# A recommender tower on one core: four tables read unsplit in the first half, and a tile's dots in two parts

## What was changed

- The order of ONE_HOT changes, so that four of the five tables behind the first five (WHOLE) have 1000 rows and are read unsplit in half 0: one fp32 product of the staged table with the one-hot matrix. They are staged in `flat`, `h1T`, `w2_sb` and `w1_sb`, and split only while half 1 is read.
- The tenth table, `w2` and `w1` are loaded later, behind one-hot indices (ids) of half 1; ids are loaded for six more steps ahead of the dense values.
- ScalarE's relative ids fall away: the one-hot matrices of half 0 are built like the others. ScalarE splits three tables ahead, and three tables are read before the first quad.
- The dots of a tile are taken in two parts of 64 samples, behind the first and third quad.
- At the end, layer 1 of tile 14 stands between the two parts of the last dots, and layer 1 of tile 15 goes to two banks, each with a ReLU of its own.

```diff
-ONE_HOT = (4, 13, 18, 19, 21, 22, 23, 5, 6, 8)
+ONE_HOT = (4, 13, 5, 6, 18, 19, 21, 22, 23, 8)
...
+    WHOLE = RAWS
...
-        cuts = [GROUPS32 * i // 4 for i in range(5)]
-        dots = [("dots", t - 1, a, b) for a, b in zip(cuts, cuts[1:])] if t > 0 else []
+        dots = []
+        if t > 0:
+            dots = [[("dots", t - 1, 0, GROUPS32 // 2)], [], [("dots", t - 1, GROUPS32 // 2, GROUPS32)]]
...
         if t == T - 1:
-            after[QUADS - 2] += [("layer2", t - 3), ("ring", t - 1), ("flat", t - 1), ("layer2", t - 2),
-                                 ("layer1", t - 1)]
+            after[QUADS - 2] += [("layer2", t - 3), ("ring", t - 1), ("flat", t - 1)]
+            after[QUADS - 1] += [("layer2", t - 2)]
...
             if t == 0:
-                out += mine
+                out += hots[len(hots) * (q + 1) // (QUADS + 1) if q else 0:len(hots) * (q + 2) // (QUADS + 1)]
...
-    END = [("dots", T - 1, 0, GROUPS32), ("layer2", T - 2), ("ring", T - 1), ("flat", T - 1), ("layer1", T - 1),
-           ("layer2", T - 1)]
+    END = [("dots", T - 1, 0, GROUPS32 // 2), ("layer1", T - 2), ("dots", T - 1, GROUPS32 // 2, GROUPS32),
+           ("layer2", T - 2), ("ring", T - 1), ("flat", T - 1), ("layer1", T - 1), ("layer2", T - 1)]
...
+    EARLY = len(HOT0) + IDS
+    SPLIT_AT = {len(HOT0) + 1 + i: WHOLE + i for i in range(O - 1 - WHOLE)}
+    SPLIT_AT[len(HOT0) + O - 3] = O - 1
...
+            if o >= WHOLE:
+                home = (flat, h1T, w2_sb, w1_sb, w1_sb)[o - WHOLE]
+                return home[a:b, :, :].rearrange("p i j -> p (i j)")[:, 0:CH[o] * D]
...
-            for o in range(O):
+            for o in range(O - 1):
                 load_table(o)
-                if o < len(HOT0):
-                    load_ids(o)
+                load_ids(o)
...
+            for n in range(len(HOT0), EARLY):
+                load_ids(n)
             sp.dma_start(dense_sb[:, :, :], dense).then_inc(dense_loaded, 16)
-            sp.dma_start(w1_sb[0:KR, :, :], w1).then_inc(weights_loaded, 16)
-            sp.dma_start(w2_sb[:, :, :], w2.rearrange("(k p) n -> p k n", p=P)).then_inc(weights_loaded, 16)
...
-            for n in range(len(HOT0), len(HOTS)):
+            for n in range(EARLY, len(HOTS)):
                 load_ids(n)
+                if n == EARLY + 2:
+                    load_table(O - 1)
+
+                    sp.dma_start(w2_sb[:, :, :], w2.rearrange("(k p) n -> p k n", p=P)).then_inc(weights_loaded, 16)
+                elif n == EARLY + 6:
+                    sp.wait_ge(low_ready, O)
+                    sp.dma_start(w1_sb[0:KR, :, :], w1).then_inc(weights_loaded, 16)
...
+                whole = h == 0 and o >= WHOLE
+                if whole:
+                    pe.wait_ge(staged[o], 32)
...
+                        if whole:
+                            mm = pe.matmul(out[:, 0:HN], raw(o, 0, ROWS)[:, chunk * D:(chunk + 1) * D],
+                                           one_hot[0:ROWS, k % SLOTS, c, :].bitcast(F32),
+                                           start=(chunk == 0), stop=(chunk == CH[o] - 1))
+                            continue
...
+            def last_layer1():
...
+                for c in range(C1):
+                    out = (h1_ps, flat_ps)[c // 2]
...
-            for o in range(O):
-                split_low(o)
-                if o < len(HOT0):
-                    build(o)
+            for o in range(len(HOT0)):
+                if o < WHOLE:
+                    split_low(o)
+                build(o)
             for kind, *of in ORDER:
+                if kind == "hot" and READ["hot", of[0], of[1]] in SPLIT_AT:
+                    split_low(SPLIT_AT[READ["hot", of[0], of[1]]])
```

More of the change, by code:

```diff
@@ L131, in plan @@
             if t == 0:
-                out += mine
+                out += hots[len(hots) * (q + 1) // (QUADS + 1) if q else 0:len(hots) * (q + 2) // (QUADS + 1)]
             out.append(("quad", t, q))
-            out += dots[q:q + 1]
+            out += dots[q] if q < len(dots) else []
             out += after[q]
@@ L175, in dlrm_tower @@
         row_of = sb("row_of", [P, len(KINDS), max(CH)])
-        minus_row = sb("minus_row", [P, len(KINDS)])
         embT = sb("embT", [P, TB, TILE, PITCH])
@@ L193, in raw @@
         def raw(o, a, b):
-            return raw_space[a:b, o % RAWS * RAW:o % RAWS * RAW + CH[o] * D]
+            if o >= WHOLE:
+                home = (flat, h1T, w2_sb, w1_sb, w1_sb)[o - WHOLE]
+                return home[a:b, :, :].rearrange("p i j -> p (i j)")[:, 0:CH[o] * D]
+            return raw_space[a:b, o * RAW:o * RAW + CH[o] * D]
         embT_ps = [ps(f"embT_ps{i}", [P, 512]) for i in range(BANKS)]
@@ L220, in dlrm_tower @@
         staged = [sem(f"staged{o}") for o in range(O)]
-        ids_relative = sem("ids_relative")
         high_ready = sem("high_ready")
@@ L264, in load_table @@
             def load_table(o):
-                if o >= RAWS:
-                    sp.wait_ge(low_ready, o - RAWS + 1)
+                if o == O - 1:
+                    sp.wait_ge(hot_used, BEFORE[len(HOT0)])
+                    sp.wait_ge(low_ready, o)
                 rows = tables[ONE_HOT[o]].rearrange("(p c) d -> p (c d)", p=ROWS)
@@ L322, in read_table @@
                 out = bank_of(("hot", h, o))
-                if h == FIRST[o]:
+                whole = h == 0 and o >= WHOLE
+                if whole:
+                    pe.wait_ge(staged[o], 32)
+                elif h == FIRST[o] or h == 1 and o >= WHOLE:
                     pe.wait_ge(low_ready, o + 1)
@@ L388, in layer1 @@
                 mm.then_inc(h1_summed, 1)
+            def last_layer1():
+                pe.wait_ge(flatT_ready, T)
+                pe.wait_ge(h1_ready, T - 1)
+                for c in range(C1):
+                    out = (h1_ps, flat_ps)[c // 2]
+                    for k in range(KC):
+                        mm = pe.matmul(out[:, c % 2 * TILE:(c % 2 + 1) * TILE], w1_sb[0:KR, k, c * P:(c + 1) * P],
+                                       flatT[0:KR, k, (T - 1) % HT * TILE:((T - 1) % HT + 1) * TILE],
+                                       start=(k == 0), stop=(k == KC - 1))
+                    if c % 2:
+                        mm.then_inc(h1_summed, 1)
             def layer2(t):
@@ L394, in layer2 @@
                 for k in range(C1):
+                    if t == T - 1 and k == C1 // 2:
+                        pe.wait_ge(h1_ready, T + 1)
                     mm = pe.matmul(h2_ps[:, :], h1T[:, k, t % HT * TILE:(t % HT + 1) * TILE], w2_sb[:, k, :],
@@ L408, in _ @@
                     turn_flat(*of)
+                elif kind == "layer1" and of[0] == T - 1:
+                    last_layer1()
                 elif kind == "layer1":
@@ L428, in build @@
                 of = ids[0:ROWS, n % IDS, :]
[L429 to L432, removed]
+                dve.wait_ge(ids_loaded[n % IDS], 16 * (n // IDS + 1))
                 for i in range(GROUPS[o]):
@@ L438, in build @@
                         chunk = i * GROUP + c
[L439 to L444, removed]
+                        done = dve.tensor_scalar(one_hot[0:ROWS, k % SLOTS, c, :], of,
+                                                 row_of[0:ROWS, KINDS.index(CH[o]), chunk:chunk + 1], None,
+                                                 ALU.is_equal)
                     done.then_inc(hot_built, 1)
@@ L469, in fill_flat @@
                     dve.wait_ge(pairs_ready, t)
+                else:
+                    dve.wait_ge(low_ready, WHOLE + 1)
                 dve.transpose(flat[:, 0:FEATS, :], by_column(0, FEATS)).then_inc(flat_filled, 1)
@@ L480, in _ @@
             dve.wait_ge(rows_ready, len(KINDS))
-            for i in range(len(KINDS)):
-                dve.tensor_scalar(minus_row[:, i:i + 1], row_of[:, i, 0:1], -1.0, None, ALU.mult).then_inc(rows_ready, 1)
-            for o in range(O):
-                split_low(o)
-                if o < len(HOT0):
-                    build(o)
+            for o in range(len(HOT0)):
+                if o < WHOLE:
+                    split_low(o)
+                build(o)
             for kind, *of in ORDER:
+                if kind == "hot" and READ["hot", of[0], of[1]] in SPLIT_AT:
+                    split_low(SPLIT_AT[READ["hot", of[0], of[1]]])
                 if kind == "hot" and READ["hot", of[0], of[1]] + LOOK >= len(HOT0):
@@ L505, in split_high @@
                          raw(o, 0, ROWS).rearrange("p (c d) -> p c d", d=D)).then_inc(high_ready, 1)
[L507 to L514, removed]
             def copy_hot(h, o):
@@ L518, in copy_hot @@
                 if h == 1:
-                    act.wait_ge(low_ready, O)
+                    act.wait_ge(low_ready, WHOLE)
                 elif h > 1:
@@ L549, in relu1 @@
                 act.wait_ge(h1_summed, n + 1)
-                if n >= T - HT:
+                if n == T - 1:
+                    at = n % HT * TILE
+                    half = C1 // 2
```

(20 more changed lines are left out.)

## What the kernel has to compute

```python
e = jnp.stack([tbl_0[ids[:, 0]], ..., tbl_26[ids[:, 26]]], axis=1)     # (2048, 27, 128)
dot = jnp.einsum('bnd,bmd->bnm', e, e)                                 # 27 x 27 per sample
z = dot.reshape(2048, 27 * 27)[:, tri_indices]                         # 351 pairs
h = jnp.concatenate([z, dense_ctx], axis=1)                            # 367
h = jnp.maximum(h @ W_top1 + b_top1, 0.0)                              # 512
h = jnp.maximum(h @ W_top2 + b_top2, 0.0)                              # 256
y = h @ W_top3                                                         # 1
```

## Baseline

| what | value |
|---|---|
| median of 3 runs | 387.62 us (386.62 to 387.89) |
| profiled execution, its own time | 386.98 us |
| its span in the profile | 385.0 us |
| TensorE busy (PE) | 340.0 us, 88% |
| VectorE busy (DVE) | 247.7 us, 64% |
| ScalarE busy (ACT) | 165.4 us, 43% |
| GpSimd busy (POOL) | 269.8 us, 70% |
| TensorE busy from 0 to 60 us | 32.3 us |
| TensorE busy from 102 to 340 us | 229.6 us |
| split table reads, L331 | 1296 instructions, 187.3 us busy |
| layer 2, L395 (two instructions for one fp32 product of 256 columns) | 128 instructions, 33.0 us busy |
| mean granted TensorE clock | 0.982 |

### Its profile

How to read it: one execution, slowest core, us unless ns; L and a number is a source line. 1 busy time by engine, 2 the same in 40 slices (tenths; PEclk the granted TensorE clock), 3 DMA queues, 4 the chain that set the end, 5 groups by cost and what they waited for, 6 DMA issues and landing times.

```text
span 385.0 us, 13940 instructions
## 1 busy us (share of the span) xinstructions
PE 340.0 (88%) x6065; PEld 305.4 (79%) x6065; DVE 247.7 (64%) x762; ACT 165.4 (43%) x224; POOL 269.8 (70%) x288
## 2 busy tenths in 40 slices
PE   1577539999989999999999999999999999999975
PEld 1566539898979888888989898898889898998754
DVE  4399647986486946685577938685468938680321
ACT  3377505544453444534453444425443534425311
POOL 6777777777777777777777777777777777777000
PEclk9999959999999999999999999999999999999989
DMA  7999965334433332433333443433332432222000
GB/s 186 233 221 214 213 168 128 88 92 84 84 84 77 85 91 74 94 78 83 84 87 77 97 78 79 91 77 83 85 92 69 97 79 69 58 52 56 15 3 1
DMA packets 22924, 36.65 MB, mean 95 GB/s; under 512 B 6240, under 2 KB 17008, under 8 KB 22864
## 3 DMA queue, kind: packets, MB, share of 16 engines
q0 software_dynamic: 8960, 18.37, 21.1%
q1 hardware_dynamic: 13904, 17.39, 19.1%
HBM read 35.73 MB, written 0.01 MB: 93 GB/s over the span
## 4 chain that ended last, share of the span: by engine, by line
PE 68%; DMA 9%; ACT 6%; issue 6%; DVE 5%; POOL 4%; POOLq 0%; ACTq 0%
PE embT_ps L331 34%; PE h_ps L386 10%; PE gram_ps L357 10%; PE h_ps L395 7%; DMA ids<-in_ids_hot 5%; PE embT_ps L341 5%; POOL emb L308 4%; DMA emb<-in_tbl,idx 3%; DVE one_hot L443 3%; ACT embT L525 3%; PE flat_ps L369 2%; ACT pairs L541 2%; ACT embT L533 1%; DVE flat L470 1%; DVE flat L471 1%
## 5 line engine op out<-in xcount | busy, mean ns | idle before, releaser
L308 POOL DMA_INDIRECT emb<-in_tbl,idx x280 | 269.0, 961 | 86.4 <-issue 83.0
L331 PE MATMUL embT_ps<-one_hot,tbl 125*128 125x256 f32 x1296 | 187.3, 297 | 27.2 <-DVE one_hot L441 14.1
L443 DVE TENSOR_SCALAR one_hot<-ids,row_of 125x256 fp32r<-125x256 int32 x572 | 179.1, 386 | 49.1 <-PE embT_ps L331 41.8
L331 PEld LDWEIGHTS embT_ps<-one_hot,tbl 125*128 125x128 f32 x1296 | 168.2, 195 | 37.7 <-issue 21.0
L525 ACT COPY embT<-embT_ps 128x256 f32<-128x256 f32 x76 | 51.7, 681 | 152.3 <-PE embT_ps L331 152.3
L533 ACT COPY embT<-embT_ps 128x512 f32<-128x512 f32 (+2 forms) x80 | 90.1, 1129 | 4.6 <-PE embT_ps L341 4.6
L357 PEld LDWEIGHTS gram_ps<-embT 128*27 128x27 f32 x4096 | 43.4, 104 | 20.1 <-issue 11.0
L357 PE MATMUL gram_ps<-embT 128*27 128x27 f32 x4096 | 52.0, 192 | 7.1 <-ACT embT L525 2.6
L341 PE MATMUL embT_ps<-ident,emb 128*128 128x128 f32 x280 | 44.1, 275 | 4.1 <-DMA emb<-in_tbl,idx 3.9
L386 PE MATMUL h_ps<-flatT,w_sb 126*128 126x256 f32 (+1 forms) x216 | 45.8, 363 | 0.6 <-ACT flatT L545 0.6
L386 PEld LDWEIGHTS h_ps<-flatT,w_sb 126*128 126x128 f32 x216 | 36.4, 190 | 5.2 <-ACT flatT L545 1.0
(11 more groups left out here) (24 smaller groups left out, 44.5 us busy)
## 6 DMA issues: line engine op xcount, KB each, us to landing
ids<-in_ids_hot SPq DMA_DIRECT2D x76, 128.0 KB
emb<-in_tbl,idx POOLq DMA_INDIRECT x280, 2.9
embT<-in_tbl SPq DMA_DIRECT2D x7, 448.0 KB
embT<-in_tbl SPq DMA_DIRECT2D x3, 560.0 KB
w_sb<-in_W_ring SPq DMA_DIRECT2D x1, 756.0 KB
w_sb<-in_W_top SPq DMA_DIRECT2D x1, 512.0 KB
embT<-in_tbl SPq DMA_DIRECT2D x7, 52.0 KB
idx<-in_idx_rows SPq DMA_DIRECT2D x1, 202.5 KB, 7.9
```

The lines of the kernel that those rows point to most:

```text
L308: pool.indirect_dma_start(emb[:, t % EB, s, :], None, tables[f][:, :], bass.IndirectOffsetOnAxis(ap=idx[:, t, f:f + 1], axis=0),).then_inc ...
L331: mm = pe.matmul(out[:, 0:HN], tbl[0:ROWS, part, AT[o] + chunk, :], one_hot[0:ROWS, k % SLOTS, c, :], start=(chunk == 0 and part == 0), st ...
L443: done = dve.tensor_scalar(columns, of, row_of[0:ROWS, KINDS.index(CH[o]), chunk:chunk + 1], None, ALU.is_equal)
```

## Timing with the edit

New time over old: 0.9903, so faster.

The changed kernel took 384.06 us (median of 12 runs, 382.77 to 385.54) and the kernel before 387.56 us in the same comparison (12 runs). The ratio is 0.9903, with a 95% interval of 0.9879 to 0.9928: 3.5 us faster. The profiled execution has a span of 381.5 us against 385.0 us.

A forecast was written before the change was run, and what follows sets the result against it. The prediction took GpSimd's gathers and their issue to bound the kernel, with the start's gain mostly lost. Tail savings of 1.2, 1.0, 0.6, 0.6 and 1.0 us summed to 4.4 us, giving 383.2 us, range 380.5 to 386.3.

The forecast's parts named there:

- GpSimd's gathers set the end: Whole kernel: 280 gathers, 269.0 us busy plus 83.0 us issue, fill 352 us without waiting; TensorE only keeps up.
- the start's gain is lost: Start of the kernel: TensorE begins tile 1 near 46 us, but the lead mostly becomes longer waits for gathers.
- VectorE's postponed splits: Tiles 1 and 2: five splits move there, where VectorE may take back half of the lead.
- the unsplit reads: Table reads at the start: about 0.5 us a chunk against 0.3, some 7 us for 32 chunks, while TensorE idles.
- The sum of the end: Tail behind the last gathers: shorter by 1.2, 1.0, 0.6, 0.6 and 1.0 us, in sum 4.4 us.
- the issue gap: Inside the last dots: a 2.00 us gap that may come again or not, counted half, 1.0 us.
- last layer 1, its ReLU, last layer 2: End of the last tile: its ReLU is halved and hidden, saving 0.6 us.
- The first term: Behind the last tile's fourth quad: tile 14's dots (0.70 us) and some 0.5 us of triangle wait go, 1.2 us.
- The second: Last dots: layer 1 of tile 14 between them and the quad's copy hidden, 1.0 us; half the issue gap, 1.0 us.
- The third term: Last turn: layer 2 of tile 14, which took 3.16 us, no longer holds it up, saving 0.6 us.
- The feared slower ending: Last tile: extra VectorE splits and the late tenth table make TensorE some 6 us late, 389.5 us; slower had chance 0.07.

## Review

### Why the prediction was right, and where its terms were off

**The main cause.** The kernel became 3.5 us faster because the work of TensorE behind the last gathers became 5.1 us shorter (from 27.7 to 22.6 us between the fourth quad of the last tile and the end), while that quad, which begins when its gathers have landed, came 1.6 us later in the profile (358.9 against 357.3 us). The new end and the two-part dots, put into the old kernel without the new start, took 384.15 us against 387.33 (0.9923, interval 0.9898 to 0.9948), the whole change 384.06 against 387.56 (0.9903, 0.9879 to 0.9928).

**That GpSimd's gathers set the end: right.** The 280 gathers and their issue filled 352 us before and 354 us after. With 56 of them left out the old kernel took 382.1 us and the changed one 368.0 us. Where the gathers bind is seen in the starts of TensorE's quads, in us:

| kernel | first quad of tile 4 | of tile 8 | of tile 14 | fourth quad of tile 15 | end of span |
|---|---|---|---|---|---|
| before | 109.4 | 195.4 | 325.1 | 357.3 | 385.0 |
| before, 56 gathers left out | 107.1 | 193.3 | 322.9 | 353.2 | 381.0 |
| whole change | 108.2 | 191.0 | 323.2 | 358.9 | 381.5 |
| whole change, 56 gathers left out | 108.4 | 190.8 | 315.4 | 344.3 | 367.1 |

A gather and its issue take 1.25 us and a tile needs 17.5 of them on average, which is 21.9 us a tile. From tile 8 to tile 14 the changed kernel took 22.0 us a tile, the pace of the gathers; with 56 of them left out it took 20.8 us. The kernel before took 21.6 us a tile in this stretch with all gathers and without the 56: TensorE set its pace, and the gathers held it only in the last two tiles.

**What the prediction did not see: the two-part dots ahead of the end.** It counted them only behind the fourth quad (1.2 us). From tile 4 to tile 8, where no trace shows a wait for a gather, the four kernels with two-part dots took 20.6 to 20.8 us a tile and the four with dots in four parts 21.3 to 21.6, whichever start they had. This is the larger part of the 14 us that the change gains with the gathers relieved: 8.8 us between tile 4 and tile 14 and 4.9 us behind the fourth quad of the last tile, while the start adds nothing up to tile 4. With all gathers the 8.8 us are hidden. Why a tile takes less time with two parts was not tried.

The Trainium skill, in Perfetto Trace Analysis, section Identifying the Most-Contended Engine, says to take the engine with the highest occupancy as the most contended and to optimize that first (for TensorE it judges headroom by the share of weight loads rather than by that of matmuls). Here occupancy alone does not tell where TensorE's time counts. In the kernel before matmuls filled 88% of the span, weight loads 79% and the gathers' busy time 70%; the 83 us of issue between the gathers do not count as busy. TensorE's time saved ahead of the last gathers brought nothing that can be measured, and time saved behind them brought the gain. The measurement decides.

**That the start's gain is lost: right in the outcome.** With the start alone changed, the kernel took 387.07 us against 386.82 (1.0015, 0.9984 to 1.0047). In the whole change the first table of the second half is read 5.2 us earlier (49.4 against 54.6 us). The prediction let VectorE's postponed splits take back half of the lead in tiles 1 and 2. The copy of the last quad came 2.5 us earlier in tile 1 (66.2 against 68.7 us) and 0.95 us earlier in tile 2 (85.38 against 86.33), so more than half was gone there. With the start alone, the first quad of tile 8 came at 192.2 us (195.4 in the kernel before, 193.1 with the new end alone) and that of tile 14 at 325.3 us (325.1 and 323.3): TensorE had waited for gathers at 219 us (2.3 us) and 307 us (1.7 us). As one profile of each scatters by some 2 us, how much lead was left for the gathers to take stays open.

The prediction also said that the unsplit reads fall into a stretch where TensorE idles. They fill that stretch: from 30 to 40 us TensorE was busy for 10.0 of 10 us, against 7.6 before. Their price was estimated a little high: 3.45 us for eight unsplit chunks against 2.1 us split, 5.4 us for the four tables and not 7.

**The sum of the end: 4.4 us predicted, 5.1 us measured.** Its terms, by the stretches between the same points of both traces:

| term | predicted | measured |
|---|---|---|
| the dots of tile 14 no longer behind the fourth quad, to the end of layer 2 of tile 13 | 1.2 | 0.7 |
| layer 1 between the last dots, quad's copy hidden (1.0), and the issue gap (half of 2.0) | 2.0 | 2.7 |
| layer 2 of tile 14 no longer holds up the last turn of the ring of pairs | 0.6 | 0.7 |
| last layer 1, its ReLU, last layer 2 | 0.6 | 1.05 |

The first term was too large. Two-part dots put 64 samples ahead of layer 1 of tile 13, whose ReLU then ended so late that layer 2 waited 0.2 us on it. The second was too small because the time that TensorE stood still inside the last dots (the gap) had been counted by half, and all of it went: 2.00 us before, 0.01 us after.

The third term was right in size, but it came from TensorE's clock and not from the order alone. In windows of both traces (after the window: its length, then busy us and instructions of PE, PEld, DVE, ACT and POOL, the granted clock, DMA share, GB/s), the layer 2 behind the gap ran at a low clock in the kernel before:

```profile
366.00:369.30 3.30, 2.42 (x242) 2.10 (x240) 0.00 (x0) 0.90 (x2) 0.00 (x0) 1.00 0.02 5
371.30:374.80 3.50, 3.50 (x27) 2.76 (x27) 1.65 (x3) 0.79 (x1) 0.00 (x0) 0.62 0.00 0
374.80:379.00 4.20, 3.56 (x27) 2.96 (x25) 0.86 (x3) 0.52 (x2) 0.00 (x0) 0.91 0.02 4
```

and in the kernel after the same layer 2 ran at full clock:

```profile
366.00:369.80 3.80, 3.79 (x151) 3.53 (x149) 0.00 (x0) 0.60 (x1) 0.00 (x0) 1.00 0.02 4
369.80:372.00 2.20, 1.89 (x8) 1.33 (x8) 1.91 (x4) 0.54 (x1) 0.00 (x0) 1.00 0.00 0
```

Between 369.3 and 371.3 us TensorE had done nothing. From 372.1 to 375.6 us the granted clock was 0.51, its lower level (1.2 GHz), and layer 2, which began at 371.6 us, took 3.16 us; after a dots part without a gap it took 2.0 us at 1.00 (2.4 GHz). The fall does not follow every such gap: with the start alone changed the gap was 2.06 us and the granted clock stayed at 1.00. There, with the old order, the last turn began 2.5 us after the last dots, as in the whole change, against 3.1 us in the kernel before. So layer 2 held up the turn only where the clock had fallen.

**What the prediction left out.** It took the gathers to end at the same time. In the profiles the last one was issued at 356.06 us before and 357.59 us after, and at 356.5 to 357.1 us in the other four kernels with all gathers. The difference comes in the main from single gathers of 1.3 to 2.2 us (others take 0.95) in the first 100 us. As the old start also shows 356.06, 356.48, 356.56 and 357.12 us, it may be scatter; with one profile of each this stays open. It is why 5.1 us in the trace became 3.5 us. The forecast of 383.2 us came as near to 384.06 us as it did by luck in part: the end gained 0.7 us more than the sum said, and the later gathers took back 1.6 us that the sum did not hold.

The feared slower ending, in which TensorE reaches the last tile 6 us late, did not come: it waited for the gathers of that tile's quads. (Its 389.5 us is 0.3 us off its own sum: 383.2 and 6 are 389.2.)

### What to carry to other kernels

When an engine that isn't the busiest issues a fixed list of transfers without a pause, add its issue time to its busy time before asking what bounds the kernel; time saved ahead of its last transfer then only lengthens the waits for it. What can be saved is the work behind its last transfer: move everything ahead of it that doesn't need it, and cut the last dependent steps in halves that overlap. Compare the two paces as well, here 21.9 us a tile for the gathers against 20.7 us for TensorE with two-part dots: a small saving in every tile stays hidden as long as the transfers are slower. To price a hidden gain, leave out part of the binding work in both kernels: here 3.5 us became 14.1.

### What the runs showed of the hardware

Four profiles with the old end (before, the start alone, the two-part dots alone, and before with fewer gathers) each have a gap of 2.0 to 2.1 us inside the last tile's 256 short dots instructions, with no wait recorded. With a layer between two runs of 128 of them the gaps of the second run were 0.01, 0.21 and 0.62 us, and 0.24 us in the changed kernel with fewer gathers. The gap always stands before the last 17 of the 256.

The traces also list the DMA packets of the instruction queue. In each of the seven traces with such a gap of 0.2 us or more, a packet of 16,384 bytes on this queue landed 1.2 to 1.4 us before the gap ended; in the kernel before it ran from 368.95 to 369.90 us and the gap from 369.30 to 371.30. In the whole change the packet had landed at 368.10 us, 1.35 us before the last 17 began. The other four gaps of 1.0 to 1.7 us for which TensorE's traces with all gathers record no wait, between 56 and 82 us, ended 1.4 to 1.6 us behind such a packet. So the gap is very likely a wait for instructions, and layer 1 between the two parts gave the packet time to land. No run moved a packet alone.

The Trainium skill, in Runtime: NRT & Kernel Launch, section Instruction fetch mechanics, says that instructions are fetched in blocks of 256 and that crossing into a new block is mostly hidden. The 2.0 us inside a run of instructions of 9 ns each (239 in 2.19 us) were not hidden.
